# Causal attention with its masked blocks one unit later, and two transpositions behind the third unit of a head

### What is the reference?

```python
xn = _layernorm(x)
q, k, v = (xn @ wq), (xn @ wk), (xn @ wv)      # each (b, s, H, HD); q and k rotated
scores = einsum('bqhd,bkhd->bhqk', q, k) * scale
scores = where(tril, scores, finfo.min)
out = einsum('bhqk,bkhd->bqhd', softmax(scores), v) @ wo
return x + out + einsum('bsi,oi->bso', xn, (W_q_nibbles - zero) * scale)
```

### What was edited?

The list of blocks is reordered: the eight diagonal blocks, which were the units 3 and 4 of a head (counted from 0), become units 4 and 5, and the blocks (2, 3) to (2, 6) become unit 3. VectorE's masks move with them. ScalarE's copy of the turned output group moves from behind the exponential of unit 4 to ahead of that of unit 3, and its rounding of a finished group from there to behind the exponential of unit 5. On TensorE, the transposition of the next head's maxima moves from behind unit 1 to behind unit 2, and that of the output group from behind unit 3 to behind unit 2. VectorE completes the maxima ahead of the fifth segment and no more behind it.

```diff
-BLOCKS = [(0, t) for t in range(1, 8)] + [(6, 7)] + [(1, t) for t in range(2, 6)] + [(t, t) for t in range(8)] + \
-         [(2, t) for t in range(3, 7)] + [(1, 6), (1, 7), (5, 6), (5, 7)] + [(2, 7), (4, 5), (4, 6), (4, 7)] + \
-         [(3, t) for t in range(4, 8)]
-DIAGONAL = (3, 4)
+BLOCKS = [(0, t) for t in range(1, 8)] + [(6, 7)] + [(1, t) for t in range(2, 6)] + [(2, t) for t in range(3, 7)] + \
+         [(t, t) for t in range(8)] + \
+         [(1, 6), (1, 7), (5, 6), (5, 7)] + [(2, 7), (4, 5), (4, 6), (4, 7)] + [(3, t) for t in range(4, 8)]
+DIAGONAL = (4, 5)
...
                 if n + 1 < PAIRS:
                     copy_rows(n + 1)
+                if turned_group(n) is not None:
+                    group_out(*turned_group(n), turn[0])
                 exps(n, 3)
                 exps(n, 4)
+                high(n, 2)
+                exps(n, 5)
                 if high_group(n) is not None:
                     group_high(high_group(n))
-                if turned_group(n) is not None:
-                    group_out(*turned_group(n), turn[0])
-                high(n, 2)
-                exps(n, 5)
                 exps(n, 6)
...
                 maxima(2, 4)
-                mask(n, 3)
-                maxima(4, 5)
                 if n + 1 < PAIRS:
                     rows_low(n + 1)
+                maxima(4, 5)
                 mask(n, 4)
-                maxima(5, NSEG)
+                maxima(5, 6)
+                mask(n, 5)
+                maxima(6, NSEG)
...
-                    if u == 1 and n + 1 < PAIRS:
+                    if u == 2 and n + 1 < PAIRS:
                         transpose_max(n + 1)
-                    if u == 3 and turned_group(n) is not None:
+                    if u == 2 and turned_group(n) is not None:
                         transpose_group(*turned_group(n), turn[0], (s_c[0], n - 1))
```

### What did one profiled run look like?

How to read it: one execution, slowest core, us unless ns; L and a number is a source line. 1 busy time by engine, 2 the same in 40 slices (tenths; PEclk the granted TensorE clock), 3 DMA queues, 4 the chain that set the end, 5 groups by cost and what they waited for, 6 DMA issues and landing times.

```text
span 1398.8 us, 29140 instructions
## 1 busy us (share of the span) xinstructions
PE 1289.9 (92%) x10944; PEld 702.1 (50%) x10944; DVE 994.3 (71%) x2270; ACT 837.2 (60%) x1327; POOL 804.0 (57%) x552
## 2 busy tenths in 40 slices
PE   3999999999999899999999999999999999999998
PEld 1444444444444345555555555555555555555544
DVE  7886688866556688777777777777777777777321
ACT  4555111022231188888887888888888888888610
POOL 0000232333334268887887887887887888888800
PEclk9999999999999999999999999999999999999999
DMA  8565956526446355574642323343453342321051
GB/s 298 213 146 131 237 180 196 151 76 211 140 149 204 97 64 69 80 120 70 110 142 84 107 86 92 110 138 96 131 171 100 119 132 84 85 85 58 29 169 53
DMA packets 149131, 175.45 MB, mean 125 GB/s; under 512 B 46080, under 2 KB 103424, under 8 KB 148992
## 3 DMA queue, kind: packets, MB, share of 16 engines
q1 hardware_dynamic: 131584, 156.81, 40.8%
q10 hardware_dynamic: 17408, 16.78, 3.7%
HBM read 113.38 MB, written 59.90 MB: 124 GB/s over the span
## 4 chain that ended last, share of the span: by engine, by line
PE 38%; DVE 28%; ACT 12%; issue 10%; POOL 8%; ACTq 3%; DMA 1%; POOLq 0%; SPq 0%; DVEq 0%
POOL arena L1100 7%; PE bank L1406 5%; PE bank L220 4%; PE bank L221 4%; DVE arena L1252 4%; PE bank L222 4%; PE bank L1407 4%; PE bank L1378 4%; ACT arena L1187 3%; DVE arena L861 3%; PE bank L1363 3%; ACTq L828 3%; DVE arena L1258 3%; DVE arena L1277 3%; PE bank L982 3%
## 5 line engine op out<-in xcount | busy, mean ns | idle before, releaser
L1100 POOL TENSOR_TENSOR arena<-arena 128x768 f16<-128x768 f32 x384 | 621.2, 1645 | 164.8 <-DVE arena L1277 138.2
L1249 DVE CUSTOM_DVE_ANT_0 bank<-bank,arena 128x128 f32<-128x128 f32 (+3 forms) x512 | 243.8, 504 | 161.0 <-PE bank L1363 160.9
L1187 ACT ACTIVATE arena<-bank,exp_scale 128x512 f32<-128x512 f32 x448 | 298.8, 682 | 74.3 <-PE bank L1378 69.1
L1194 ACT ACTIVATE arena<-arena 128x768 f16<-128x768 f32 (+1 forms) x320 | 248.1, 775 | 4.7
L220 PE MATMUL bank<-wslot,xnT_h 128*128 128x512 f16 x640 | 243.9, 381 | 2.7 <-DVE arena L1292 1.5
L222 PE MATMUL bank<-wslot,xnT_l 128*128 128x512 f16 x640 | 242.8, 379 | 0.0
L1378 PE MATMUL bank<-arena 98*128 98x128 f16 (+3 forms) x1152 | 220.9, 273 | 23.6 <-ACT arena L1187 20.3
L221 PE MATMUL bank<-wslot,xnT_h 128*128 128x512 f16 x640 | 242.7, 379 | 0.0
L1363 PE MATMUL bank<-arena 96*128 96x512 f16 (+3 forms) x768 | 220.5, 327 | 5.6 <-DVE arena L1252 5.6
L1406 PE MATMUL bank<-arena 128*128 128x65 f16 x2304 | 175.8, 194 | 39.6 <-ACT arena L1165 27.6
L1406 PEld LDWEIGHTS bank<-arena 128*128 128x128 f16 x2304 | 159.4, 96 | 80.0 <-issue 53.1
(11 more groups left out here) (114 smaller groups left out, 1706.6 us busy)
## 6 DMA issues: line engine op xcount, KB each, us to landing
arena<-v_scr SPq DMA_DIRECT2D x64, 130.0 KB, 2.5
arena<-in_L_attn_x SPq DMA_DIRECT2D x16, 512.0 KB, 7.5
q_scr<-arena ACTq DMA_DIRECT2D x64, 128.0 KB
k_scr<-arena ACTq DMA_DIRECT2D x64, 128.0 KB
w_scr<-arena SPq DMA_DIRECT2D x32, 256.0 KB, 2.2
arena<-q_scr SPq DMA_DIRECT2D x64, 128.0 KB, 2.5
arena<-k_scr SPq DMA_DIRECT2D x64, 128.0 KB, 2.4
wslot<-w_scr SPq DMA_DIRECT2D x16, 512.0 KB, 4.2
```

Source lines behind the costliest of these rows:

```text
L1100: nc.gpsimd.tensor_tensor(p_l[:, n % 2, cs], p32[:, cs], p_h[:, n % 2, cs], ALU.subtract).then_inc(s_lop, 1)
L1187: act.activation(p32[:, 512 * u:512 * u + 512], src, ACT.Exp, scale=exp_scale[:]).then_inc(s_exp, 1)
L1194: act.activation(p_h[:, n % 2, at:end], p32[:, at:end], ACT.Copy).then_inc(s_hi, 1)
L1249: nc.vector.tensor_tensor_reduce(src, src, later_keys[:, 512 - w:512], 1.0, -3.0e38, ALU.add, ALU.max, dst).then_inc(s_max, 1)
```

### What were the times without the change?

| | us |
|---|---|
| time, median of 3 (1398.44 to 1400.18) | 1399.5 |
| the profiled execution, its own time | 1400.67 |
| its span | 1398.8 |
| TensorE (PE) busy | 1289.9 (92%) |
| VectorE (DVE) busy | 994.3 (71%) |
| ScalarE (ACT) busy | 837.2 (60%) |
| GpSimd (POOL) busy | 804.0 (57%) |

### Faster or slower?

The kernel now needs 3.5% less time.

The changed kernel took 1350.95 us (median of 4 runs, 1348.39 to 1352.49) against 1399.24 us for the kernel before in the same session: a ratio of 0.9653, with a 95% interval of 0.9636 to 0.967. The profiled execution has a span of 1350.6 us, at a granted clock of 0.994. TensorE did the same work, 1288.8 us busy against 1289.9 us. Everything up to the 64 heads is unmoved: the first of VectorE's casts that mark the heads starts at 506.71 us, and at 506.55 us before.

A forecast was written before the change was run, and what follows sets the result against it. The prediction took TensorE, about 92% busy in the attention stage, to bound the kernel, so only its pauses could be won. 20 + 15 + 9 - 10 = 34 us off 1399.5 gave 1365 us; it predicted 1366 us, range 1350 to 1388.

The forecast's parts named there:

- the group's copy: First product with the values waits 39.7 us in 29 heads for ScalarE's copy; half expected to stay: minus 20 us.
- the maxima's transposition: On TensorE, it waits 19.0 us in 60 heads for a copy, long done one unit later: say minus 15 us.
- exponentials: Score units wait 19.3 us for exponentials; with masks one unit later the eighth waits for a mask instead: minus 9 us.
- new stalls: Above all the sixth and seventh unit waiting on a later mask and on the turned group: plus 10 us.
- The rounding: ScalarE's 1.0 us rounding every fourth head, now behind the sixth exponential, helps the eighth unit; nothing more counted.
- The rival: Sixth unit waits 0.8 us, seventh and eighth 0.3 us, fourth held back: near 1408 us; chance of slower 0.09.

### Why was the prediction right in direction and too small in size?

The prediction gave 1366 us, from 34 us off (20 for the group's copy, 15 for the maxima's transposition, 9 for exponentials, less 10 for new stalls). Measured were 48 us off, 1350.95 us, 1 us inside the lower end of the stated range. That it fell inside is in part luck: the 15 us for the maxima's transposition never came, and about 19 us more than counted came from the exponentials.

In what follows a head with a turned group is one with n%4=3 (the group's high part) or n%4=0 (its low part), 28 heads in all; 15 heads (n%4=2) have a rounding, and the 19 others are plain. Units of scores are counted from one.

**The main cause** is in two parts. First, the 1.0 us copy of the turned group left the path between the masked exponentials and the first product with the values; it now runs ahead of the fourth exponential, where ScalarE had idled 0.66 us for the first mask. The group's transposition had to move with it. With the two transpositions and the copy moved alone the kernel took 1362.8 us, 35 us less than the kernel before beside it, all of it in the heads with a turned group, 1.23 us each. Second, with the masks one unit later the eighth unit needs a mask to be done and no more the sixth exponential, behind which ScalarE's chain of masked exponentials and rounding used to end. With the masks moved alone the kernel took 1375.1 us, 22 us less: 0.47 us in a plain head and 1.27 us in one with a rounding and 0.50 us in heads n%4=0, against a loss of 0.69 us in heads n%4=3. The halves don't add up (35 + 22 against 48). Once the copy has moved, the masks take back 0.4 us in every head with a turned group; moved alone they cost these heads 0.1 us on average. Beside the other half each is worth less: with the group's transposition and copy put back the changed kernel took 1375.0 us, 24 us more, and without the moved masks and the rounding's new place it took 1362.8 us, 12 us more.

**The group's copy: half of its wait would stay, 20 us won.** The size held, and the mechanism in one kind of head. The wait of the first product with the values, 39.7 us in 29 heads before, vanished, and the 28 heads fell by 0.80 us each, 22 us. In heads n%4=0 the forecast wait came in its place: the sixth unit waits 0.52 us for the delayed fourth exponential. In heads n%4=3 it didn't come, and about the same time was lost to a stall that the prediction didn't have, told below; there the size was right by luck. What stays is a matter of the joint change: without the moved masks the sixth unit waits for a mask, and the heads gain 1.23 us.

**The maxima's transposition: 15 us.** This step failed. Where the next head's maxima are transposed, the waits before showed 19.0 us in 60 heads, and the prediction took them for lost time of TensorE. They stand in a row of PEld, the weight load. The timeline of a plain head before, matmuls first, then the load:

```profile
919.77 0.38 PE L222 MATMUL bank<-wslot,xnT_l 128*128 128x512 f16 x1
919.99 0.27 PE L1414 MATMUL bank<-arena 128*8 128x128 f32 x1
920.10 0.38 PE L1378 MATMUL bank<-arena 98*128 98x512 f16 x1
...
919.96 0.08 PEld L1414 LDWEIGHTS bank<-arena 128*8 128x8 f32 x1 [0.30 <-issue]
```

The transposition follows the matmul ahead of it after 0.22 us, as the matmuls around it follow those of 512 columns, so nothing was lost. With this transposition alone put back into the changed kernel it took 1350.1 us and no head was longer.

**The exponentials: 9 us.** This step failed in size. In the kernel before, units of scores waited 19.3 us for exponentials; the term was half of that. The eighth unit's wait went whole: the 7.6 us that are left are the sixth unit's, 0.52 us in each head n%4=0. And the trace shows that the idle time before the eighth unit understates what it cost. The plain head n = 45, before and then after, TensorE (the first line of each is a fill, the second the last product with the values ahead of the unit):

```profile
1082.17 0.38 PE L222 MATMUL bank<-wslot,xnT_l 128*128 128x512 f16 x1
...
1082.60 0.19 PE L1407 MATMUL bank<-arena 128*128 128x65 f16 x1
1083.04 0.39 PE L1378 MATMUL bank<-arena 98*128 98x128 f16 x2 [0.25 <-ACT arena L1187]
```

```profile
1047.20 0.38 PE L222 MATMUL bank<-wslot,xnT_l 128*128 128x512 f16 x1
...
1047.63 0.19 PE L1408 MATMUL bank<-arena 128*128 128x65 f16 x1
1047.66 0.38 PE L1379 MATMUL bank<-arena 98*128 98x128 f16 x2
```

The unit comes 0.44 us behind the last product with the values before, and 0.03 us behind it after: 0.41 us won, of the 0.47 us by which this kind of head fell, where the row says 0.25 us. The last product is shown as 0.19 us long though the next could start 0.03 us later. The Trainium skill (Perfetto Trace Analysis, Summary: the profiler window per engine type) says that the end of a TensorE instruction is an estimate and not observed; this trace agrees, with starts 0.03 us apart under durations of 0.19 us. Over 19 plain heads and 15 with a rounding, 0.47 and 1.27 us make 28 us, three times the term.

**The rounding: nothing more was counted for its move.** That is what its place brought: with the rounding alone put back the changed kernel took 1350.5 us. But the 0.80 us by which heads with a rounding were longer than plain ones (12.98 against 12.18 us) all went, by the moved masks. In the kernel before TensorE and ScalarE show the path, head 46:

```profile
1093.63 1.04 ACT L1153 ACTIVATE arena<-arena 128x1024 f16<-128x1024 f32 x1
...
1096.03 0.39 PE L1378 MATMUL bank<-arena 98*128 98x128 f16 x2 [1.05 <-ACT arena L1187]
```

The 1.04 us rounding stood ahead of the sixth exponential, for which the eighth unit waited 1.05 us. The prediction had this wait in the 19.3 us that it halved; with the masks one unit later it goes whole.

**The new stalls: 10 us.** No run separates them as a sum. Against the transpositions and the copy alone, the moved masks cost 12.62 - 12.18 = 0.44 us in heads n%4=0 and 12.72 - 12.29 = 0.43 us in heads n%4=3, 12 us over 28 heads. But in heads n%4=0 that is the wait for the fourth exponential, which the 20 us of the copy's term had already left in. In heads n%4=3 the trace shows another stall. VectorE's cast at the start of the head takes 2.13 us in place of 0.75 us, because GpSimd holds it up (told in the last section), and the products for the maxima then wait for VectorE. TensorE in head 43 of the changed kernel:

```profile
1018.47 0.23 PE L1364 MATMUL bank<-arena 96*128 96x128 f16 x1 [0.27 <-DVE arena L1252]
...
1019.75 0.28 PE L1364 MATMUL bank<-arena 96*128 96x256 f16 x1 [0.17 <-DVE arena L1252]
```

What removing the cast's delay would be worth in the changed kernel was not run. The heads n%4=3 are only 0.10 us longer than the heads n%4=0, so an estimate from these two periods is 14 x 0.10 = 1.4 us, if the sixth unit's wait then comes there too.

The rival, 1408 us by waits of the sixth to eighth unit, did not come: only the sixth waits, 0.52 us in every fourth head, and no matmul of a unit waits for a mask.

### What carries over to other kernels?

An idle time of weight loads is lost only if the matmul behind it is late too: compare the starts of neighbouring matmuls with their usual distance, and do the same where an idle time of TensorE is to be sized. Where an in-order engine must wait for another anyway, put there the work that others wait for; here a 1.0 us copy moved into a 0.66 us wait gave 1.23 us in each head with a turned group. When a period gets shorter, look at what now meets in time: test half-changes, since one half alone can lose (14.21 us against 13.52 us) what the other half hides.

### What did the runs show of the hardware that was not expected?

VectorE's cast of 1152 columns from float32 to float16 takes 0.75 us, but about 2.13 us beside GpSimd's subtraction of 1024 columns. In the kernel before the two met only at the end, and after the change in full. Head 43, before and then after:

```profile
1049.03 0.86 DVE L1277 CAST arena<-arena 128x1152 f16<-128x1152 f32 x1
...
1047.15 2.12 POOL L1116 TENSOR_TENSOR arena<-arena 128x1024 f16<-128x1024 f32 x1
```

```profile
1015.69 2.13 DVE L1277 CAST arena<-arena 128x1152 f16<-128x1152 f32 x1
...
1015.06 2.14 POOL L1116 TENSOR_TENSOR arena<-arena 128x1024 f16<-128x1024 f32 x1
```

In both the cast ends 0.62 us after GpSimd does (1049.89 against 1049.27 us, 1017.82 against 1017.20 us), nearly as if it had stood still until then; GpSimd is not slowed, 2.12 and 2.14 us. The Trainium skill (SBUF — State Buffer, Who interferes with whom) says that a cast can run in a mode that also takes the port pair that VectorE shares with GpSimd, and that whoever issues first holds that pair for its whole instruction while the other is fully blocked. The trace agrees, with 2.13 us for 0.75 us. With the masks moved alone and GpSimd's subtraction 4.7 us later against the cast, the cast was back at 0.75 us and the kernel took 1358.1 us in place of 1375.1 us. This meeting had come about by nothing but shorter heads. In both kernels GpSimd is done with this subtraction 13.22 us after the start of the cast before. The next cast starts 12.98 us after that one in the kernel before, so they meet for 0.24 us, and 11.71 us after it in the changed kernel, so they meet for 1.51 us.
